# Exponentials of two heads in one ScalarE instruction, an earlier key copy, and more fillers

### Which function is being tuned?

```python
x = x + tanh(g_xattn[0]) * xattn(layernorm(x), ctx, ...)      # x: (4, 256, 256) float32
# xattn: q, k rotated by position; H = 32 heads of 8
logits = einsum('bqhd,bkhd->bhqk', q, k) / sqrt(8)
w = softmax(logits, axis=-1)
attn = einsum('bhqk,bkhd->bqhd', w, v)                        # then @ Wout + bout
x = x + tanh(g_ffn[0]) * ffn(layernorm(x))                    # experts, not touched
```

### What does the change do?

One ScalarE instruction takes the exponentials of two heads, over two neighbouring PSUM banks, and TensorE's waits for banks count these pairs. The copy of keys and queries out of `T_BANK` always stands ahead of the early pair. Heads 0 and 1 of the shifted scores are issued interleaved with head 3 of the plain scores. The last two groups use bank pairs as well. `WARM_START` goes from 8 to 11 matmuls, `WARM_FILL`, used in steps 0 to 2, from 3 to 6.

```diff
--- before.py
+++ after.py
@@ -34,7 +34,7 @@
 BF16 = mybir.dt.bfloat16
 
 P = 128
-WARM_UP, WARM_START, WARM_FILL = 7, 8, 3
+WARM_UP, WARM_START, WARM_FILL = 7, 11, 6
 BANK = 512
 
 
@@ -229,15 +229,17 @@
 
         ATTN_STEPS = [NG * (b + 1) + 5 for b in range(B - 1)]
         PROJ_STEPS = {NG * (b + 1) + 7 + 2 * t: (b, t) for b in range(B - 1) for t in range(TB)}
-        SB, STB = len(S_BANK), len(ST_BANK)
+        SB = len(S_BANK)
         OUT_BANK = T2_BANK[:, N:2 * N]
 
 
-        LAST_ST = {GROUPS - 2: [ST_BANK[0], ST_BANK[1], S_BANK[0], S_BANK[1]],
-                   GROUPS - 1: [S_BANK[2], ST_BANK[0], ST_BANK[1], S_BANK[0]]}
+        LAST_ST = {GROUPS - 2: (3, 0), GROUPS - 1: (2, 0)}
+
+        def st_pair(g, half):
+            return LAST_ST[g][half] if g in LAST_ST else 3
 
         def st_bank(g, n):
-            return LAST_ST[g][n] if g in LAST_ST else ST_BANK[n % STB]
+            return banks[st_pair(g, n // 2) + n % 2]
 
         xf = x.rearrange("b (t p) d -> p (b t) d", p=P)
         of = out.rearrange("b (t p) d -> p (b t) d", p=P)
@@ -534,12 +536,13 @@
                     act.activation(gf[:, :], gf[:, :], ACT.Tanh).then_inc(act_step, 1)
 
 
-            def exponentials(g, n):
-                act.wait_ge(st_mm, 4 * g + n + 1)
-                if n == 0 and g >= 2:
+            def exponentials(g, half):
+                bank = st_pair(g, half)
+                act.wait_ge(st_mm, 4 * g + 2 * half + 2)
+                if half == 0 and g >= 2:
                     act.wait_ge(pv_mm, g - 1)
-                act.activation(probs[g % 2][:, :, n, :],
-                               st_bank(g, n)[:, :].rearrange("p (t q) -> p t q", t=TB),
+                act.activation(probs[g % 2][:, :, 2 * half:2 * half + 2, :].rearrange("p t h q -> p h t q"),
+                               psum[:, bank:bank + 2, :].rearrange("p h (t q) -> p h t q", t=TB),
                                ACT.Exp, scale=SCALE).then_inc(exp_ok, 1)
 
             def queries_with_max(g):
@@ -552,23 +555,18 @@
 
             def step(i):
                 g, late = i - 2, i - 3
-                busy = i in ATTN_STEPS or i in PROJ_STEPS
                 if i - 1 in ATTN_STEPS:
                     transposed_attention(ATTN_STEPS.index(i - 1))
                 if 0 <= late:
-                    exponentials(late, 2)
-                    exponentials(late, 3)
+                    exponentials(late, 1)
                 if i >= 5 and i % 2:
                     outputs_copied((i - 5) // 2)
-                if busy and i + AHEAD < GROUPS:
+                if i + AHEAD < GROUPS:
                     evacuate_t(i + AHEAD)
                 if 0 <= g:
                     exponentials(g, 0)
-                    exponentials(g, 1)
                 if i >= 1:
                     queries_with_max(i - 1)
-                if not busy and i + AHEAD < GROUPS:
-                    evacuate_t(i + AHEAD)
 
             def transposed_attention(b):
                 act.wait_ge(aT_mm, b + 1)
@@ -578,16 +576,13 @@
 
             for i in range(GROUPS):
                 step(i)
-            exponentials(GROUPS - 3, 2)
-            exponentials(GROUPS - 3, 3)
+            exponentials(GROUPS - 3, 1)
             queries_with_max(GROUPS - 1)
             exponentials(GROUPS - 2, 0)
+            outputs_copied(PAIRS - 2)
             exponentials(GROUPS - 2, 1)
-            outputs_copied(PAIRS - 2)
-            exponentials(GROUPS - 2, 2)
-            exponentials(GROUPS - 2, 3)
-            for n in range(4):
-                exponentials(GROUPS - 1, n)
+            exponentials(GROUPS - 1, 0)
+            exponentials(GROUPS - 1, 1)
             outputs_copied(PAIRS - 1)
 
 
@@ -1067,12 +1062,14 @@
                 def call(kt):
                     if kt == 0 and n == 0:
                         pe.wait_ge(q2_ok, i + 1)
-                    if kt == 0 and i < GROUPS - 2 and 4 * i + n >= STB:
-                        pe.wait_ge(exp_ok, 4 * i + n - STB + 1)
-                    if kt == 0 and i == GROUPS - 2 and n < STB:
-                        pe.wait_ge(exp_ok, 4 * i + n - STB + 1)
+                    if kt == 0 and 0 < i < GROUPS - 2:
+                        pe.wait_ge(exp_ok, 2 * i + n // 2)
+                    if kt == 0 and i == 0 and n >= 2:
+                        pe.wait_ge(exp_ok, 1)
+                    if kt == 0 and i == GROUPS - 2 and n < 2:
+                        pe.wait_ge(exp_ok, 2 * i)
                     if kt == 0 and i == GROUPS - 1 and n:
-                        pe.wait_ge(exp_ok, 4 * i + n - GH)
+                        pe.wait_ge(exp_ok, 2 * (i - 1) + 1 + n // 2)
                     ins = pe.matmul(st_bank(i, n)[:, kt * N:(kt + 1) * N],
                                     QK[i % RING][h, 1, kt * P:(kt + 1) * P], QT[i % 2][h, :], start=True, stop=True)
                     if kt == TB - 1:
@@ -1097,7 +1094,7 @@
 
                 b, g = i // NG, i % NG
                 second = i % 2
-                pe.wait_ge(exp_ok, 4 * i + 4)
+                pe.wait_ge(exp_ok, 2 * i + 2)
                 if i and not second:
                     pe.wait_ge(o_ok, i // 2)
                 for kt in range(TB):
@@ -1172,8 +1169,7 @@
                 if i >= 1:
                     transposed_with_max(i - 1)
                 if shifted:
-                    pairs(score(i, 3), shifted_score(i - 2, 0))
-                    pairs(shifted_score(i - 2, 1))
+                    pairs(score(i, 3), shifted_score(i - 2, 0), shifted_score(i - 2, 1))
                 else:
                     pairs(score(i, 3))
                 if weighted:
```

### What does the profiler show before the change?

The page is one execution under the profiler, slowest core; times in us unless marked ns, Lnnn a source line. Parts: engine busy times, 40 slices in busy tenths (PEclk is TensorE's granted clock), DMA queues, the critical chain, the costliest instruction groups (busy, mean ns, idle before and its releaser), DMA issues.

```text
span 432.6 us, 8195 instructions
## 1 busy us (share of the span) xinstructions
PE 411.8 (95%) x2631; PEld 315.7 (73%) x2631; DVE 264.5 (61%) x525; ACT 190.4 (44%) x371; POOL 154.5 (36%) x295
## 2 busy tenths in 40 slices
PE   8789989999999889999999999999999999999995
PEld 5566656666666467768888888888888888888884
DVE  7898788787887476255455555555555555555554
ACT  4695998889888736222222222222222222222221
POOL 8356333211111025324444444444444444444430
PEclk9999999999999999989999999999999999999999
DMA  8200000000000079499943333333333333333103
GB/s 226 82 2 0 4 2 0 2 3 2 2 2 0 2 219 314 105 277 339 243 120 102 96 94 96 94 98 97 97 97 97 97 97 97 97 97 97 48 0 99
DMA packets 27960, 39.42 MB, mean 91 GB/s; under 512 B 3633, under 2 KB 22113, under 8 KB 27937
## 3 DMA queue, kind: packets, MB, share of 16 engines
q1 hardware_dynamic: 26897, 39.11, 32.5%
q10 hardware_dynamic: 1040, 0.01, 0.1%
HBM read 37.93 MB, written 1.18 MB: 90 GB/s over the span
## 4 chain that ended last, share of the span: by engine, by line
PE 63%; DVE 1%; ACT 0%; DVEq 0%; issue 0%; ACTq 0%
PE psum L1242 30%; PE psum L1259 30%; PE psum L1297 1%; PE psum L1218 1%; PE psum L959 0%; DVE attn L946 0%; PE psum L1212 0%; PE psum L1156 0%; PE psum L1279 0%; DVE xT L939 0%; DVEq L78 0%; PE psum L1144 0%; ACT Vx L577 0%; PE psum L1273 0%; PE psum L1116 0%
## 5 line engine op out<-in xcount | busy, mean ns | idle before, releaser
L661 ACT ACTIVATE hh<-hu 128x512 fp32r<-128x512 f32 x88 | 55.6, 633 | 188.0 <-DVE hu L928 188.0
L928 DVE SCALAR_TENSOR_TENSOR hu<-psum,b1cols,G 128x512 f32<-128x512 f32 x88 | 65.8, 751 | 111.0 <-PE psum L1242 101.3
L815 DVE TENSOR_REDUCE nmax<-psum 128x2 f32<-128x512 f32 x128 | 79.4, 684 | 9.4 <-PE psum L1058 9.4
L541 ACT ACTIVATE probs<-psum 128x512 f32<-128x512 f32 x128 | 70.6, 618 | 17.4 <-PE psum L1076 17.4
L1259 PE MATMUL psum<-hh,w2h 128*128 128x512 f32 (+1 forms) x188 | 73.3, 390 | 0.0
L1259 PE MATMUL psum<-hh,w2l 128*128 128x512 f32 (+1 forms) x188 | 73.3, 390 | 0.0
L1259 PE MATMUL psum<-hl,w2h 128*128 128x512 f32 (+1 forms) x188 | 73.2, 389 | 0.0
L934 DVE SCALAR_TENSOR_TENSOR hl<-hu,hh 128x512 fp32r<-128x512 f32 x88 | 61.2, 698 | 9.2 <-ACT hh L661 9.2
L460 POOL CAST w2h<-w 128x256 fp32r x44 | 17.8, 405 | 130.2 <-PE psum L1259 130.2
L1242 PE MATMUL psum<-xTh,w1h 128*128 128x512 f32 (+1 forms) x188 | 58.8, 394 | 0.0
L1242 PE MATMUL psum<-xTl,w1h 128*128 128x512 f32 (+1 forms) x188 | 58.5, 392 | 0.0
(11 more groups left out here) (146 smaller groups left out, 490.0 us busy)
## 6 DMA issues: line engine op xcount, KB each, us to landing
G<-gates_by_expert SPq DMA_DIRECT2D x40, 256.0 KB, 4.0
w<-in_L_ffn_rw_dram SPq DMA_DIRECT2D x4, 1408.0 KB, 11.9
w<-in_L_ffn_rw_dram SPq DMA_DIRECT2D x2, 2816.0 KB, 18.5
G<-gates_by_expert SPq DMA_DIRECT2D x8, 448.0 KB, 3.7
G<-gates_by_expert SPq DMA_DIRECT2D x8, 384.0 KB, 3.4
G<-gates_by_expert SPq DMA_DIRECT2D x8, 320.0 KB, 3.6
G<-gates_by_expert SPq DMA_DIRECT2D x8, 192.0 KB, 3.9
x_sb<-in_x_dram SPq DMA_DIRECT2D x4, 256.0 KB, 4.3
```

Source lines behind the costliest of these rows:

```text
L541: act.activation(probs[g % 2][:, :, n, :], st_bank(g, n)[:, :].rearrange("p (t q) -> p t q", t=TB), ACT.Exp, scale=SCALE).then_inc(exp_ok, 1)
L661: act.activation(hh[(SHT + j) % 2][:, cols], hu[2 * j + half][:, :], ACT.Relu).then_inc(rhh_ok, 1)
L815: dve.tensor_reduce(nmax[i % 2][:, :, n], S_BANK[(4 * i + n) % SB][:, :].rearrange("p (t k) -> p t k", t=TB), AX.X, ALU.max, negate=True). ...
L928: dve.scalar_tensor_tensor(out=hu[2 * (j % 2) + half][:, :], in0=H_BANK[2 * (j % 2) + half], scalar=b1cols[:, bass.ds(it * len(G) + j, 1)] ...
```

### How fast was the old version?

| | before |
|---|---|
| time, median of 3 runs | 437.9 us (435.26 to 439.64) |
| profiled execution, its own time | 434.62 us |
| its span | 432.6 us |
| PE (TensorE matmul) busy | 411.8 us, 95% |
| DVE (VectorE) busy | 264.5 us, 61% |
| ACT (ScalarE) busy | 190.4 us, 44% |
| POOL (GpSimd) busy | 154.5 us, 36% |
| PE busy in 40 to 60 us | 19.12 of 20 us |
| ACT busy in 40 to 60 us | 18.08 of 20 us |
| DVE busy in 40 to 60 us | 16.43 of 20 us |

### What happened to the run time?

Slower: a run takes 0.68% more time than it did.

| | before | changed |
|---|---|---|
| time, median of 20 runs each on one chip | 437.65 us (433.23 to 445.26) | 439.76 us (436.05 to 443.51) |
| ratio | | 1.0068, 95% interval 1.0043 to 1.0093 |
| profiled execution, its own time | 434.62 us | 441.06 us |
| its span | 432.6 us | 439.1 us |
| mean granted TensorE clock in it | 0.996 | 0.990 |

The changed kernel is slower by 0.7%. The ratio leaves out the executions that lie over 1.5% above their kernel's fastest (six of 20 before, one of 20 after), which is why the medians lie 2.1 us apart and the ratio says 3.0 us (0.0068 of 437.65). The spans of the two profiled executions lie 6.5 us apart, further than the kernels do, so their difference has to be taken apart.

A forecast was written before the change was run, and what follows sets the result against it. The prediction took a ring of hand-overs in the attention pipeline, with no engine saturated for long, to set the step. It summed 437.9 + 2 (fillers) + 1 (ring) = 440.9, taken as 440.5 us, range 433 to 446.

The forecast's parts named there:

- added fillers: Three more dummy matmuls in each of three filling steps: up to 2.8 us of added time, counted as 2.
- ring of hand-overs: Attention pipeline: exponentials, query copy, reciprocal, row maxima and shifted scores free one another in turn; slowing counted as 1 us.
- one wide exponential costs as much as two overlapped ones: ScalarE in attention: one exponential over 1024 elements estimated at 1.08 us, the same as two overlapped ones.
- lies mostly beside the ring: Attention steps: what the change removes is mostly outside the cycle of waits that sets the step; no separate size given.
- the pair costs 0 to 0.15 us a step: Some 28 attention steps: score banks without second buffer, later query copy; 0 to 4 us net, likeliest 1.
- The key copy ahead of the early pair: Attention steps: removes TensorE's 0.23 us wait, but little comes back because TensorE next waits for VectorE.
- a later query copy: Attention steps: the query copy comes after the key copy and moves later; counted within 0 to 0.15 us a step.
- The fillers as plain work: While the pipeline fills: three took 0.94 us; three more in three steps add up to 2.8 us, counted 2.
- TensorE stood still for nothing else: Filling steps: fillers ended at 37.82 and the next scores began at 37.87, so no other wait was seen.
- fillers are only work: Filling steps: dummy matmuls only add time, counted as 2 us, with no term for TensorE's clock.
- the three longer fillers before the first step: Before the first attention step: these hide behind waits and add nothing.

### Why was the prediction right in size and wrong in its parts?

The forecast was 440.5 us, slower by about 2.6 us, from two terms: 2 us for added fillers and 1 us for a slower ring of hand-overs (their sum was 440.9, taken as 440.5). The measured median is 439.76 us, slower by 0.68% (0.43 to 0.93%). The size came out by luck: two errors cancelled, the pairing priced too low and the fillers, which gained at the median, priced as a loss.

The main cause is the pairing of the score banks. With everything of the change but the pairing, the kernel took 435.5 us; with the pairing and the old copy order it took 439.4 us on the same chip. In the traces the 28 steps that follow the three filling steps took 97.1 us with single exponentials and 100.7 us with pairs, and the drain behind the last step grew from 7.7 to 8.2 us at full clock. While one exponential reads both banks, TensorE cannot write the next shifted scores into either.

- That one wide exponential costs as much as two overlapped ones: nearly right. It ran 1.02 us where the two took 1.08 us (the estimate was 1.08). But the step that what the change takes out, and with it ScalarE's time, lies mostly beside the ring failed. With pairs the exponentials are the ring: exponential, shifted scores, exponential, twice in a step. From one exponential to the next it took 1.71 us, twice that is 3.42, and the steps at this place took 3.34 to 3.42 us. When the pair was handed over at once but computed by two instructions, the 28 steps took 103.7 us instead of 100.7. Against 97.1 us for single exponentials handed over one by one, the common hand-over costs 6.6 us and the wide instruction gives 3.0 us back.
- That the pair costs 0 to 0.15 us a step, likeliest 1 us in all, was mis-sized: the mechanism was named, that the third head's scores wait for both early exponentials, but only half of it. The third head's scores started 0.18 us behind the plain score beside them in most steps. The first head's scores wait likewise for both late ones: 0.14 to 0.50 us behind the plain score, where it had been at most 0.10 us. The pairing measured 3.6 us in 28 steps (0.13 us a step, within the bounds given) and 0.5 us in the drain, which had no term: about 4 us in all. Against this stand 0.7 us that the new copy order and interleaving gave with single exponentials (97.8 to 97.1 us for the 28 steps), so the term of 1 us, which was net of them, measured about 3.4.
- The key copy ahead of the early pair was to give TensorE little, since it waits for VectorE next: right. TensorE's waits for that copy (3.0 us from 44 to 140 us) went away, and undoing the order beside the pairs left the 28 steps at 100.69 us, the same. The fear that a later query copy lengthens the steps fell with the same run.
- The fillers as plain work: 1.48 us in three steps, where up to 2.8 was bounded and 2 counted. The three added fillers took 0.66 us a step (1.60 in place of 0.94), not 0.94. The reading that TensorE stood still for nothing else failed too: the six matmuls of plain scores behind the fillers took 0.88 us, in the changed kernel 0.50 us at the same clock. A wait of 0.38 us was inside that row of the profile, and the fillers took its place.
- The step that failed outright is that fillers are only work. The fillers alone, put into the kernel before, made it faster: 435.8 against 438.2 us at the median, ratio 0.9958 (0.9922 to 0.9994). Their twelve executions had mean clocks of 0.990 to 1.000, those of the kernel before 0.941 to 0.996. Taken out of the changed kernel, they left it at 444.6 us with clocks of 0.941 to 0.979; in its profiled execution TensorE, busy 2.88 of 4 us at the start of the fill instead of 3.62, dropped from 2.4 to 1.2 GHz near 35.5 us and came back only near 80 us. The profile of the kernel before had a clock of 1.00 in this stretch although TensorE was busy only 2.96 of the same 4 us, so that number alone does not tell when the clock falls. Of its executions with a low mean clock none was profiled; that they fell at the same place is likely, not shown. Most of the difference between 2.88 and 3.62 us lies from 30 to 32 us (1.17 and 1.89 us busy), that is in the three longer fillers before the first step, which the prediction put at nothing; whether they or the ones in the filling steps hold the clock was not tried. The Trainium skill ("TensorE: Matmul & The Clock Gate", "What's actually happening") says that the clock is gated by how busy TensorE has recently been, and that the outcome varies between runs of one kernel; the runs agree with the second (the same kernel had mean clocks of 0.941 to 0.996). As to the first, the clock stayed at 1.00 through the fill in the profiles of all five kernels with the longer fillers; but in the changed kernel with the old fillers it stayed down for 44 us, in a stretch in which TensorE was busy 41.94 of 42 us by the trace, and why it did stays open.

So at the median the parts are about -2.5 us for the fillers with their clock, -0.5 us for order and interleaving, +4 us for the pairing, together +1 us, beside a measured 2.1 us; the intervals of the single ratios are 3 to 7 us wide, so the split is no finer than that. The fillers' part depends on how often the clock falls. On another chip, where the kernel before had a median of 441.3 us, fillers, order and interleaving together gave 5.8 us, and the kernel with pairs and the old copy order was 1.9 us faster than the kernel before at the median, though its shortest execution was 2.1 us longer (436.4 and 434.3 us). The profiled executions differed by 6.5 us because the kernel before was caught near its best clock (0.996), and the changed kernel in an execution whose clock fell in the drain (10.5 instead of 8.2 us). Why the clock falls in the drain in some executions and not in others was not tried.

### What carries over to other kernels?

Merging the consumer's instructions over two buffers merges their hand-over too. Where these two were each other's second buffer, the producer now stands while both are read, and here that cost more than the wider instruction gave. Whether a second pair of buffers would make the merge pay was not tried. Before calling dummy matmuls dead work, look at the mean clock of many executions, not of the one profiled. The spread of the times alone does not tell: the changed kernel's 20 spread over 1.7% with clocks of 0.987 to 0.998. A row that merges several matmuls can hide a wait; its length against the same row elsewhere shows it.

### What did the runs show of the hardware?

A fall of TensorE's clock near 35.5 us, in the changed kernel with the old fillers, did not end after a few steps: it stayed at 1.2 GHz for some 44 us, though TensorE was busy 41.94 of 42 us from 38 to 80 us. With the longer fillers, 1.5 us of time in all, none of 12 executions of the otherwise unchanged kernel had a mean clock below 0.990; without them 15 of 17 on the same chip had, and 20 of 23 on another. Later falls were shorter and came at different places: in the drain (0.50 from 152 to 156 us) in one execution with pairs, in the experts (0.50 from 192 to 196 us) in another.
